# Softmax probabilities of a first attention stage: turned by DMA after their split, not by TensorE before it

### Which function is being tuned?

```python
initial, remaining = hidden_states[:, :256], hidden_states[:, 256:]
comp = relu(initial @ W1 + b1) @ W2 + b2
comp = comp.reshape(B, 64, 4, D).mean(axis=2)               # 64 keys
remaining_out = cross_attn(remaining, comp, Wq, Wk, Wv, Wo) # 16 heads of 16
initial_out = causal_self_attn(initial, Wq, Wk, Wv, Wo)
x = layernorm(x + concatenate([initial_out, remaining_out], axis=1))
logits = x @ Wg + bg                                        # 8 experts, top 1
...
# in each attention:
probs = softmax(Q @ K.T / 4, axis=-1)
out = probs @ V
```

### What was edited?

The exponentials stay as they lie. ACT makes their float16 copy `ph` from SBUF, DVE makes the rest `pl` from SBUF, and two DMA transpositions on SP's queue write `pth` and `ptl`. PE's eight transposes for each unit are gone. The list of each engine is put in another order, tile buffers of `rows` and `pos` go from two to three, and the routing steps lag one or two units more.

```diff
-        pth, ptl = sb("pth", [P, 1024], F16), sb("ptl", [P, 1024], F16)
+        ph, pl = ([sb(f"{name}{i}", [P, 1024], F16) for i in range(2)] for name in ("ph", "pl"))
+        pth, ptl = ([sb(f"{name}{i}", [P, 8, P], F16) for i in range(2)] for name in ("pth", "ptl"))
...
 (SP)
+                for u in range(UNITS):
+                    loads_till(u - 1)
+
+                    need(sp, pv_ready, u - 1)
+                    sp.wait_ge(ph_done, u + 1)
+                    sp.dma_start(pth[u % 2][:, :, :], ph[u % 2][:, :], transpose=True).then_inc(pth_in[u % 2], 16)
+                    sp.wait_ge(pl_done, u + 1)
+                    sp.dma_start(ptl[u % 2][:, :, :], pl[u % 2][:, :], transpose=True).then_inc(ptl_in[u % 2], 16)
...
 (ACT)
-                    if 0 <= n < UNITS:
-                        for i in range(2):
-
-                            act.wait_ge(t_ready, 2 * n + i + 1)
-                            act.activation(pth[:, 512 * i:512 * i + 512], ps_t[i][:, :], ACT.Copy).then_inc(pth_done, 1)
...
                         act.activation(prob[u % 2][:, :], ps_s[u % 2][:, :], ACT.Exp, scale=float(HD) ** -0.5).then_inc(exp_done, 1)
+
+                        need(act, pth_in[u % 2], 16 * (u // 2))
+                        act.wait_ge(exp_done, u + 1)
+                        act.activation(ph[u % 2][:, :], prob[u % 2][:, :], ACT.Copy).then_inc(ph_done, 1)
-                    g = group_done(n, 6)
+                    g = group_done(n, 7)
...
 (PE)
-                    for j in range(4):
-                        ins = pe.transpose(ps_t[i][:, P * j:P * j + P],
-                                           prob[n % 2][:, 512 * i + P * j:512 * i + P * j + P], c["ident"][:, :])
-                    ins.then_inc(t_ready, 1)
...
+                    u = n + 2
+                    if u < UNITS:
+
+                        pe.wait_ge(max_done, u + 1)
...
+                        pe.transpose(MT, mx[u % 2][:, :], c["ident"][:, :]).then_inc(mt_ready, 1)
...
+                        for got_in, turned, parts_of in ((pth_in, pth, (0, 1, 2)), (ptl_in, ptl, (0, 1))):
+                            pe.wait_ge(got_in[n % 2], 16 * (n // 2 + 1))
+                            for j in range(8):
...
+                                for i in parts_of:
+                                    ins = pe.matmul(out, turned[n % 2][:, j, :], val[i], start=turned is pth and i == j == 0,
+                                                    stop=turned is ptl and i == 1, skip_group_check=True)
...
 (DVE)
-                            dve.wait_ge(pth_done, 2 * n + i + 1)
-                            dve.tensor_tensor(ptl[:, 512 * i:512 * i + 512], ps_t[i][:, :], pth[:, 512 * i:512 * i + 512], SUB
-                                              ).then_inc(ptl_done, 1)
+                    low_rows(n - 1)
+                    if job_at(n - 1):
+                        low_job(*job_at(n - 1))
+                    if 0 < n <= UNITS:
+                        attended_tile(n - 1)
...
+                    u = n + 1
+                    if 0 <= u < UNITS:
+
+                        dve.wait_ge(ph_done, u + 1)
+                        need(dve, ptl_in[u % 2], 16 * (u // 2))
+                        dve.tensor_tensor(pl[u % 2][:, :], prob[u % 2][:, :], ph[u % 2][:, :], SUB).then_inc(pl_done, 1)
```

More of the change, by code:

```diff
@@ L188, in turned_counts, with turned_till, job_ahead @@
     return counts
+def turned_till(n):
+    return sum(bool(turned_pieces(i)) for i in range(n))
+def job_ahead(n):
+    for i in range(n - 1, -1, -1):
+        if job_at(i):
+            return job_at(i)
+    return "keys", 0, 0
 def layer0_attention(nc, dr, c, raw_w, raw_got):
@@ L230, in layer0_attention @@
         rstd = [sb(f"rstd{i}", [P, 1], F32) for i in range(2)]
-        rows = [sb(f"out{i}", [P, 4, ROW], F32) for i in range(2)]
+        rows = [sb(f"out{i}", [P, 4, ROW], F32) for i in range(3)]
         lga, lg = sb("lga", [P, 4, EXPERTS], F32), sb("lg", [P, 4, EXPERTS], F32)
@@ L238, in layer0_attention @@
         pf, pf2 = sb("pf", [P, 4, EXPERTS], F32), sb("pf2", [P, 4, EXPERTS], F32)
-        pos = [sb(f"pos{i}", [P, 4], I32) for i in range(2)]
+        pos = [sb(f"pos{i}", [P, 4], I32) for i in range(3)]
         ps_s = [ctx.enter_context(nc.psum_tensor(f"a_ps_s{i}", [P, 1024], F32)) for i in range(2)]
@@ L261, in sig @@
             return nc.alloc_semaphore("a_" + name)
-        xt_in, rows_got, scattered = ([sig(f"{name}{i}") for i in range(2)] for name in ("xt_in", "rows_got", "scattered"))
+        xt_in, rows_got = ([sig(f"{name}{i}") for i in range(2)] for name in ("xt_in", "rows_got"))
+        scattered = [sig(f"scattered{i}") for i in range(3)]
         xh_done, xl_done = sig("xh_done"), sig("xl_done")
@@ L274, in layer0_attention @@
             sig(n) for n in ("s_ready", "max_done", "mt_ready", "mts_done", "sh_ready", "exp_done"))
-        t_ready, pth_done, ptl_done = sig("t_ready"), sig("pth_done"), sig("ptl_done")
+        ph_done, pl_done = sig("ph_done"), sig("pl_done")
+        pth_in, ptl_in = ([sig(f"{name}{i}") for i in range(2)] for name in ("pth_in", "ptl_in"))
         pv_ready, rs_done, o_done = sig("pv_ready"), sig("rs_done"), sig("o_done")
@@ L323, in _, with loads_till @@
                 loads += [(5 * i + 2, weights_load, i) for i in range(2 * EXPERTS)]
-                for _, load, i in sorted(loads, key=lambda entry: entry[0]):
-                    load(i)
+                loads.sort(key=lambda entry: entry[0])
+                def loads_till(n):
+                    while loads and loads[0][0] < n:
+                        _, load, i = loads.pop(0)
+                        load(i)
+                for u in range(UNITS):
[5 more added lines that the diff above has]
+                    sp.dma_start(ptl[u % 2][:, :, :], pl[u % 2][:, :], transpose=True).then_inc(ptl_in[u % 2], 16)
+                loads_till(2 * UNITS)
             @block.gpsimd
@@ L334, in _ @@
                 split_x(1)
-                for n in range(0, UNITS + 6):
+                for n in range(0, UNITS + 8):
                     job = job_at(n - 1)
@@ L353, in _ @@
                         if t % 4 == 0:
-                            need(pool, scattered[g % 2], 64 * (g // 2))
-                            pool.tensor_copy(rows[g % 2][:, :, D + 1:D + 2].rearrange("p j a -> p (j a)"), c["ids"][:, 4 * g:4 * g + 4]
+                            need(pool, scattered[g % 3], 64 * (g // 3))
+                            pool.tensor_copy(rows[g % 3][:, :, D + 1:D + 2].rearrange("p j a -> p (j a)"), c["ids"][:, 4 * g:4 * g + 4]
                                              ).then_inc(ids_done, 1)
@@ L359, in _ @@
                         pool.nop(nofuse=True)
-                        pool.tensor_scalar(rows[g % 2][:, t % 4, 0:D], r[t % 2][:, :], mv[t % 2][:, 0:1], rstd[t % 2][:, :], SUB, MUL
+                        pool.tensor_scalar(rows[g % 3][:, t % 4, 0:D], r[t % 2][:, :], mv[t % 2][:, 0:1], rstd[t % 2][:, :], SUB, MUL
                                            ).then_inc(x1_done, 1)
@@ L364, in _ @@
                         split_x(K)
-                    g = group_done(n, 6)
+                    g = group_done(n, 8)
                     if g is not None:
@@ L374, in _ @@
                                 out=dr["routed"][:, :],
-                                out_offset=bass.IndirectOffsetOnAxis(ap=pos[g % 2][:, j:j + 1], axis=0),
-                                in_=rows[g % 2][:, j, :], in_offset=None).then_inc(scattered[g % 2], 16)
-                for i in range(2):
-                    pool.wait_ge(scattered[i], 64 * (B * GROUPS // 2))
+                                out_offset=bass.IndirectOffsetOnAxis(ap=pos[g % 3][:, j:j + 1], axis=0),
+                                in_=rows[g % 3][:, j, :], in_offset=None).then_inc(scattered[g % 3], 16)
+                for i in range(3):
+                    pool.wait_ge(scattered[i], 64 * len(range(i, B * GROUPS, 3)))
             @block.scalar
@@ L460, in _ @@
                 split_x(1)
-                for n in range(-1, UNITS + 6):
+                for n in range(-2, UNITS + 7):
                     u = n + 1
-                    if u < UNITS:
-                        act.wait_ge(mt_ready, u + 1)
-                        act.activation(mts[u % 2][:, :], MT, ACT.Copy, scale=-1.0).then_inc(mts_done, 1)
-                    if 0 <= n < UNITS:
-                        for i in range(2):
-                            act.wait_ge(t_ready, 2 * n + i + 1)
-                            act.activation(pth[:, 512 * i:512 * i + 512], ps_t[i][:, :], ACT.Copy).then_inc(pth_done, 1)
-                    if u < UNITS:
+                    if 0 <= u < UNITS:
                         act.wait_ge(sh_ready, u + 1)
+                        need(act, pl_done, u - 1)
                         act.activation(prob[u % 2][:, :], ps_s[u % 2][:, :], ACT.Exp, scale=float(HD) ** -0.5).then_inc(exp_done, 1)
-                    g = group_done(n, 6)
```

(162 more changed lines are left out.)

### Where does the old version spend its time?

How to read it: one execution, slowest core, us unless ns; L and a number is a source line. 1 busy time by engine, 2 the same in 40 slices (tenths; PEclk the granted TensorE clock), 3 DMA queues, 4 the chain that set the end, 5 groups by cost and what they waited for, 6 DMA issues and landing times. The chain is left out here.

```text
span 1784.2 us, 37132 instructions
## 1 busy us (share of the span) xinstructions
PE 1598.3 (90%) x13992; PEld 1400.2 (78%) x13992; DVE 1202.4 (67%) x2527; ACT 860.0 (48%) x1523; POOL 560.8 (31%) x752
## 2 busy tenths in 40 slices
PE   3999999999980999999679999899989999899995
PEld 3888888888870888888568888788877888788884
DVE  3688888888876666666456566675666756666556
ACT  3555555555533333333355355553645545455443
POOL 0154445445465345444311211212122121211111
PEclk8899999999985999999899999999999999999998
DMA  3131222122112222222122342123321334112240
GB/s 107 31 96 32 73 90 73 49 88 64 61 55 71 89 69 68 69 67 71 55 43 42 71 83 51 41 60 80 74 56 40 63 66 89 41 38 54 54 79 24
DMA packets 202012, 112.67 MB, mean 63 GB/s; under 512 B 152398, under 2 KB 192975, under 8 KB 201712
## 3 DMA queue, kind: packets, MB, share of 16 engines
q1 hardware_dynamic: 192000, 83.81, 20.1%
q0 software_dynamic: 9840, 26.48, 4.2%
HBM read 48.12 MB, written 27.47 MB: 42 GB/s over the span
## 5 line engine op out<-in xcount | busy, mean ns | idle before, releaser
L1712 ACT ACTIVATE c_prob<-c_ps_s,c_nmax 128x128 f32<-128x128 f32 (+7 forms) x64 | 74.5, 1164 | 203.0 <-DVE c_nmax L1981 203.0
L2057 DVE TENSOR_TENSOR c_hl<-c_sq,c_hh 128x512 fp32r<-128x512 f32 x128 | 88.3, 690 | 77.9 <-ACT c_hh L1752 77.7
L1839 PE MATMUL c_ps_o<-c_vh,c_pth 128*128 128x256 f16 x544 | 123.9, 275 | 15.0 <-issue 10.2
L1840 PE MATMUL c_ps_o<-c_vl,c_pth 128*128 128x256 f16 x544 | 123.6, 275 | 0.0
L89 PE MATMUL c_ps_s<-c_xh,c_eh 128*128 128x512 f32 (+3 forms) x320 | 121.1, 378 | 2.7 <-DVE c_el L1997 1.5
L1659 POOL TENSOR_TENSOR c_ve<-c_mv,g_eps 128x1 f32<-128x1 f32 x64 | 27.3, 427 | 296.5 <-DVE c_mv L2051 296.5
L1981 DVE TENSOR_REDUCE c_nmax<-c_ps_s 128x1 f32<-128x128 f32 (+7 forms) x64 | 81.8, 1286 | 56.7 <-PE c_ps_s L1829 56.7
L1676 POOL TENSOR_TENSOR c_fve<-c_fmv,g_eps 128x4 f32<-128x4 f32 x16 | 4.6, 287 | 358.8 <-DVE c_fmv L2030 358.8
L91 PE MATMUL c_ps_s<-c_xh,c_el 128*128 128x512 f32 (+3 forms) x320 | 116.9, 365 | 0.0
L90 PE MATMUL c_ps_s<-c_xl,c_eh 128*128 128x512 f32 (+3 forms) x320 | 116.8, 365 | 0.0
L1892 PE MATMUL c_ps_t<-c_th,l_fcT 128*128 128x512 f32 x256 | 102.3, 399 | 14.4 <-ACT c_th L1734 14.4
(11 more groups left out here) (355 smaller groups left out, 5989.7 us busy)
## 6 DMA issues: line engine op xcount, KB each, us to landing
b_xin<-routed SPq DMA_DIRECT2D x72, 129.0 KB, 2.1
a_raw<-in_xT_dram SPq DMA_DIRECT2D x32, 256.0 KB, 3.0
a_rows<-in_x_dram SPq DMA_DIRECT2D x16, 512.0 KB, 4.0
raw_w<-in_mw_dram SPq DMA_DIRECT2D x16, 512.0 KB
c_x<-x SPq DMA_DIRECT2D x16, 512.0 KB, 4.0
out_dram<-c_r POOLq DMA_DIRECT2D x16, 512.0 KB, 3.4
c_pth<-c_ph SPq DMA_TRANSPOSE x96, 3.0
c_ptl<-c_pl SPq DMA_TRANSPOSE x96, 3.0
```

What stands on the lines that cost most here:

```text
L1839: pe.matmul(out, pth[u % 2][:, at + t, :], vh[:, t, :], start=t == 0, stop=False)
L1840: pe.matmul(out, pth[u % 2][:, at + t, :], vl[:, t, :], start=False, stop=False)
L2057: dve.tensor_tensor(hl[f % 3][:, :], sq[f % 2][:, :], f32(hh[f % 3][:, :]), SUB).then_inc(hl_done.sem, 1)
```

### How long did it take before?

| | |
|---|---|
| Median of 3 runs | 1788.18 us |
| Profiled execution | 1785.99 us |
| Its span | 1784.2 us |
| PE busy over the span | 1598.3 us (90%) |
| DVE | 1202.4 us (67%) |
| ACT | 860.0 us (48%) |
| POOL | 560.8 us (31%) |
| DMA, mean over the span | 63 GB/s |

### Did it help?

The edit cost 2.8% of the run time.

| | before | after |
|---|---|---|
| Median (4 runs each) | 1787.01 us | 1838.03 us |
| Ratio, 95% interval | | 1.0278 [1.0252, 1.0304] |
| Span of the profiled execution | 1784.2 us | 1835.4 us |
| First to last exponential of the stage (80 units) | 477.5 us | 525.9 us |

The change made the kernel 51 us slower. The last row is taken from the starts of the stage's exponentials (36.16 and 513.67 us before, 36.28 and 562.20 us after): 48.4 of the 51.2 us by which the spans differ lie between them.

A forecast was written before the change was run, and what follows sets the result against it. The prediction took TensorE (PE) to bound the first stage, with DVE taking over after the change. Saving 52 us over 80 units, less about 6 us at the ends, gave 46 us net: 1742 us, 8 times in 10 within 1712 to 1784.

The forecast's parts named there:

- The new way to the values: First stage: exponential, copy, rest and transposition, landing 3.0 us after issue, have nearly two units before PE needs them; hidden.
- The way to a slower kernel: First stage: transpositions queued behind expert weights and scatters cost twice, land late; unit 6.4 us, kernel near 1820; slower overall 0.11.
- The milder way: First stage: DVE's all-SBUF subtraction beside a half-busy POOL stretches to 1.6 us and halves the gain; no separate chance given.
- The transpositions take 2.2 us of all DMA engines a unit and fit.: First stage: half a MB more a unit at 4.3 us per MB, beside 1.3 us now; share near 65%.
- PE loses up to 1.18 us of work a unit: First stage: eight transposes a unit leave PE, at most 1.18 us, taking it from some 5.8 to 4.6 to 4.8 us.
- DVE takes over at about 4.9 us a unit.: First stage: DVE loses two subtractions (1.28 us), gains one (about 1.1 us), stays near 4.9 us and becomes the bound.
- The unit goes from 6.07 to 5.4 us.: First stage: DVE's 4.9 us plus some stalls give 5.4 us a unit, 0.65 us less, 52 us over 80 units.
- The ends of the stage cost 6 us more.: Ends of the first stage: the longer lag and the first transpositions add about 6 us.

The follow-up runs named there:

- half of the added traffic: Changed kernel without the low half's transposition, PE reading the high tile instead: 1823.61 us; same edit on the kernel with all block loads later: 1752.27 us.
- the queue free: Changed kernel with the eight opening block loads issued three units later and the other block loads one unit later: 1771.91 us, ratio 0.9940.

### Why was the prediction wrong?

The prediction was 1742 us, 46 us faster; measured were 1838.03 us, 51 us slower.

**The main cause is a blocked queue.** SP issues its transfers in the order of its list. The change put each unit's two transpositions on the list that already held the input loads, and left loads at places where their buffer is not yet free, because POOL has still to split the block in it. At each of the three changes of sequence SP stood twice at such a load, and the transpositions behind it went out late: PE waited up to 12.9 us at a time. With only the eight opening loads moved three units later, the ratio to the kernel before fell from 1.0278 to 0.9984, some 53 us; with the other block loads one unit later too, to 0.9940. Together that is 0.0338 x 1787 = 60 us; the intervals of the two runs overlap, so the second part, some 8 us, is less sure.

**Step by step:**

- *The new way to the values (exponential, copy, rest, transposition) has nearly two units before PE asks for it and should be hidden.* This step failed. It counted exponential, copy, rest and landing, but not the issue: it took it that SP would be free when the tile was ready. The list of loads in the kernel, which the change kept, shows that it would not. The first block load for a sequence stands 13 units ahead of that sequence, while the split that frees its buffer runs 11 units ahead, and the profile of before had SP standing 309.8 us in all for POOL's splits (27 times, up to 21.3 us). That wait was harmless there, as nothing urgent was behind it:

```profile
SPq L172 <- POOL a_xl L331: 309.8, 27, 21.3
```

- *The way to a slower kernel* was named as full-size transpositions that cost twice the estimate and land too late, queued behind other traffic, at 1820 us. The symptom is right (tiles late at PE), the cause is not: with half of the added traffic and the old order of the loads the kernel still took 1823.61 us, with the stalls in place (the steps from unit 10 to 14 took 41.25, 42.69 and 42.67 us). The milder way, DVE's subtraction stretched to 1.6 us, did not occur: it took 1.23 us.
- *The transpositions take 2.2 us of all DMA engines a unit and fit.* Mis-sized. With the queue free, 200 to 340 us held 24 pairs of transpositions at a DMA share of 0.84: 0.84 x 140 / 24 = 4.9 us a unit, 1.3 us of which were there before, so 3.6 us. The estimate came from a queue's mean over large loads and smaller transpositions together. It does not fit without loss: with the queue free, leaving out the second transposition gave 24 us, and PE's 17.2 us of waits for transposed tiles went to 0.6. That run also freed PE of the need for the later tile and SP of an issue of 1.3 us, so the 24 us are the price of the transposition and not shown to be that of its traffic alone. The Trainium skill has a rate for it, in "DMA: Bandwidth & Descriptors", "Latency and other measured facts": 261 GB/s in one kernel. Here the second transposition of 262 KB took 4.9 - 0.58 x 140 / 26 = 1.8 us of all engines (0.58 is the share without it, with 26 units in the stretch), some 147 GB/s beside the stage's other transfers; the measurement decides.
- *PE loses up to 1.18 us of work a unit, which leaves it 4.6 to 4.8 us, and stops being the bound.* Right for the stage as a whole: with the queue free, four transposes a unit added on PE left the time as it was (ratio 0.9926 against 0.9940). The size was missed: from 200 to 340 us PE was busy 128.78 us for 24 units, 5.4 us each, in part at a lower clock, and 47.17 of 50 us from 200 to 250 us, where the clock was 0.99 and a unit took 5.5 us, so 5.2 us each. In the units that open a sequence, where the clock is low, PE may still be the bound (below).
- *DVE takes over at about 4.9 us a unit.* Nearly right: with the queue free it was busy 121.87 us for 24 units, 5.1 us each; its new subtraction took 1.23 and not 1.1 us. From 200 to 250 us it was busy 47.30 of 50 us. Where the second transposition was left out as well, DVE was what PE waited for longest.
- *The unit goes from 6.07 to 5.4 us.* Not reached. Between the first and the last exponential a unit took 6.04 us before, 6.66 after, 5.86 with the queue free and 5.59 with the second transposition left out too.
- *The ends of the stage cost 6 us more.* Mis-sized: the time before the first exponential and after the last grew by 2.8 us in the changed kernel and by 0.7 us with the queue free.
- *The clock.* The sum has no term for it; it takes the 1.00 of before as given. It fell to 0.84 from 200 to 340 us, and with the queue free it was 0.90.

**What the sum gives.** In ratios to the kernel before: forecast 0.9742, measured 1.0278. Of the 0.0536 between them the blocked queue is 0.0338 (60 us) and the second transposition 0.0136 (24 us), both shown by taking them away. The last 0.0062 (11 us) is not settled. The first transposition may cost as the second does, which no run tried; DVE's 5.1 us a unit in place of 4.9 is another candidate, and the lower clock a third. In the kernel with the free queue, two stretches around one sequence change read

```profile
200.00:250.00 50.00, 47.17 (x707) 43.50 (x706) 47.30 (x97) 32.73 (x50) 35.28 (x38) 0.99 0.89 170
285.00:300.00 15.00, 14.14 (x111) 12.66 (x112) 9.78 (x19) 4.55 (x8) 5.18 (x5) 0.54 0.65 153
```

The second of them in the kernel before, which at that time is in the same six units of its third sequence:

```profile
285.00:300.00 15.00, 14.71 (x191) 12.27 (x189) 12.74 (x37) 8.09 (x19) 6.38 (x11) 1.00 0.07 20
```

From 200 to 250 us PE is near full speed and units come every 5.5 us (30 to 37: 208.96 to 247.35 us). From 285 to 300 us it is busy 94% of the time with a granted clock of 0.54, so nearly all of it at the lower of its two levels, 1.2 GHz, and its matmuls over 256 columns follow each other every 0.21 us, before every 0.12 us. DVE is busy 9.78 of the 15 us and ACT 4.55. The price shows in the first six units of sequences two to four: by the starts of the exponentials they took 109.5 us in all before and 120.9 us with the queue free, 11.4 us more though PE has less to do. With four added transposes or matmuls a unit they took 129.3 and 128.8 us, but 126.3 us also without them, in the kernel with only the opening loads moved. Each figure is from one profiled execution, and no run brought the clock back, so that the clock accounts for this loss is argued and not shown. The rise and fall itself was not explained: half of the added traffic, with the queue free, left the stretch from 200 to 340 us at 0.90, and the additions on PE left it at 0.90 and 0.93. The Trainium skill says in "TensorE: Matmul & The Clock Gate", "Part 1: The HAM clock gate", that activity releases a clock that is throttled by default. The stalls agree (0.82 from 225 to 262 us with them, 0.98 without); the added transposes and matmuls, which raised activity and gave little clock, and the 0.54 at 94% busy do not confirm it.

### What carries over to other kernels?

Before an urgent transfer goes onto an engine's list of transfers, read what stands ahead of it and what each of those entries waits for: a load that may wait for its buffer is harmless only among loads. In a profile the sign is a DMA that "lands late" while the issuing queue shows one transfer that took 12 us to issue; ask when it was issued before asking how fast it moved. Then the fix is to place every load behind the event that frees its buffer, not as early as possible.

### What did the runs show of the hardware?

- A transfer that waited for its buffer held up every transfer behind it on the same engine's list: SP stood 12.5 and then 13.9 us at a load, and PE waited 12.95 us for the first transposition behind it.
- A transposition of 128x1024 float16 from SBUF to SBUF took 1.8 us of all 16 DMA engines beside other transfers. Issuing one held SP's queue 1.26 us in the median.
- PE can run at its lower level while it is nearly always busy (94% busy, granted clock 0.54, 285 to 300 us of the kernel with the free queue, whose mean from 200 to 340 us is 0.90). The kernel before showed 1.00 from 60 to 480 us.
- With the queue free, 320 further transposes on PE, placed before it waits for the row maxima, cost no time over the whole kernel that could be measured (ratio 0.9926 [0.9903, 0.9950] against 0.9940 [0.9909, 0.9971]).
